# A selective-scan layer with a gated product chain: steps of side work moved by one or two states in the tables that place them

## The diff under test

Only numbers in the tables change: the state behind which a step stands moves by one or two. No instruction is added, removed or resized. The tables are read by these functions: `at` gives the step of a key for an item, `due` the items whose step stands at a state, and `has` says which items have the step at all (for instance, `e`, `eo` and `es` only those of the first chunk, `m` and `mo` only those of the second, `n` and `no` only those of the third).

```diff
--- before.py
+++ after.py
@@ -44,64 +44,64 @@
 MORE = [
     {"vs": (19,), "es": (19,), "zs": (19,), "uo": (13, 15), "d": (4, 5),
      "rl": (6, 7), "ex": (7, 8), "ln": (8, 10), "dd": (9, 10),
-     "e": (10, 11), "eo": (11, 12), "m": (10, 11), "mo": (11, 12),
-     "u": (12, 12), "z": (14, 15), "zo": (16, 16), "v": (16, 17),
+     "e": (10, 10), "eo": (11, 12), "m": (10, 11), "mo": (11, 12),
+     "u": (11, 12), "z": (14, 15), "zo": (17, 17), "v": (16, 17),
      "g": (16,)},
     {"vs": (19,), "es": (19,), "zs": (19,), "d": (4, 5), "rl": (6, 7),
      "ex": (7, 8), "ln": (8, 10), "dd": (9, 10), "m": (10, 11),
-     "mo": (11, 12), "u": (12, 12), "uo": (13, 14), "z": (14, 15),
-     "zo": (16, 16), "v": (16, 17), "g": (16,)},
-    {"vs": (19,), "es": (19,), "zs": (19,), "n": (10, 11), "no": (11, 12),
+     "mo": (12, 12), "u": (12, 12), "uo": (13, 14), "z": (14, 15),
+     "zo": (17, 17), "v": (16, 17), "g": (16,)},
+    {"vs": (19,), "es": (17,), "zs": (19,), "n": (10, 11), "no": (12, 12),
      "d": (4, 5), "rl": (6, 7), "ex": (7, 8), "ln": (8, 10), "dd": (9, 10),
-     "m": (10, 11), "mo": (11, 12), "u": (12, 12), "uo": (13, 14),
-     "z": (14, 15), "zo": (16, 16), "v": (16, 17), "g": (16,)},
-    {"g": (17,), "dd": (9, 12), "d": (4, 4)}]
+     "m": (10, 11), "mo": (11, 12), "u": (12, 12), "uo": (14, 15),
+     "z": (14, 14), "zo": (16, 16), "v": (16, 17), "g": (16,)},
+    {"g": (17,), "dd": (8, 11), "d": (4, 4)}]
 MNEXT = [
-    {"d": (6, 6), "rl": (7, 8), "ex": (8, 9), "ln": (9, 10), "dd": (10, 11),
-     "e": (5, 6), "eo": (6, 7), "m": (10, 11), "mo": (11, 12),
-     "u": (11, 12), "uo": (12, 13), "z": (4, 4), "zo": (5, 6),
-     "v": (13, 13), "vs": (17,), "es": (17,), "zs": (17,), "g": (16,),
-     "vo": (14, 14)},
+    {"d": (6, 6), "rl": (7, 8), "ex": (8, 10), "ln": (9, 10),
+     "dd": (10, 11), "e": (5, 6), "eo": (6, 7), "m": (10, 11),
+     "mo": (11, 12), "u": (11, 12), "uo": (12, 14), "z": (3, 4),
+     "zo": (4, 6), "v": (13, 13), "vs": (17,), "es": (17,), "zs": (17,),
+     "g": (15,), "vo": (14, 14)},
     {"rl": (8, 10), "g": (17,), "d": (6, 7), "ex": (8, 10), "ln": (9, 11),
-     "dd": (10, 12), "m": (10, 11), "mo": (11, 12), "u": (11, 12),
-     "uo": (12, 13), "z": (4, 4), "zo": (5, 6), "v": (13, 13), "vs": (17,),
+     "dd": (9, 11), "m": (9, 10), "mo": (11, 12), "u": (11, 12),
+     "uo": (12, 13), "z": (2, 2), "zo": (5, 6), "v": (13, 13), "vs": (17,),
      "zs": (17,), "vo": (14, 14)},
-    {"dd": (9, 10), "d": (6, 7), "rl": (8, 10), "ex": (8, 10),
+    {"dd": (9, 10), "d": (6, 7), "rl": (8, 10), "ex": (8, 11),
      "ln": (9, 11), "m": (10, 11), "mo": (11, 12), "u": (11, 12),
-     "uo": (12, 13), "z": (4, 4), "zo": (5, 6), "v": (13, 13), "vs": (17,),
-     "zs": (17,), "g": (16,), "vo": (14, 14)}]
+     "uo": (12, 13), "z": (4, 4), "zo": (5, 7), "v": (13, 13), "vs": (17,),
+     "zs": (17,), "g": (16,), "vo": (14, 15)}]
 MLAST = [
-    {"z": (12, 12), "zo": (14, 16), "d": (5, 6), "eo": (14, 14),
+    {"z": (12, 12), "zo": (14, 16), "d": (6, 7), "eo": (14, 14),
      "rl": (9, 10), "u": (-2, -1), "uo": (0, 0), "v": (0, 0), "vs": (1,),
      "x": (3,), "xo": (5,), "ex": (9, 10), "ln": (9, 10), "dd": (11, 12),
      "e": (14, 15), "m": (12, 13), "mo": (14, 15), "zs": (20,), "g": (16,),
      "es": (20,)},
     {"u": (-2, -1), "uo": (0, 0), "v": (0, 0), "vs": (1,), "x": (3,),
-     "xo": (5,), "d": (6, 7), "rl": (8, 9), "ex": (9, 10), "ln": (9, 10),
-     "dd": (11, 12), "e": (14, 15), "eo": (13, 14), "m": (12, 13),
-     "mo": (14, 15), "z": (14, 15), "zo": (16, 16), "zs": (20,), "g": (16,),
-     "es": (20,)},
-    {"v": (0, 1), "xo": (5,), "ex": (8, 10), "x": (4,), "zs": (20,),
-     "u": (-2, -1), "uo": (0, 0), "vs": (1,), "d": (6, 7), "rl": (8, 9),
+     "xo": (5,), "d": (6, 7), "rl": (9, 10), "ex": (9, 10), "ln": (9, 11),
+     "dd": (11, 12), "e": (15, 17), "eo": (13, 14), "m": (12, 12),
+     "mo": (14, 15), "z": (13, 14), "zo": (16, 18), "zs": (20,), "g": (16,),
+     "es": (19,)},
+    {"v": (0, 0), "xo": (5,), "ex": (8, 10), "x": (4,), "zs": (20,),
+     "u": (-1, -1), "uo": (0, 0), "vs": (1,), "d": (6, 6), "rl": (8, 9),
      "ln": (9, 10), "dd": (11, 12), "e": (14, 15), "eo": (13, 14),
      "m": (12, 13), "mo": (14, 15), "z": (14, 15), "zo": (16, 16),
-     "g": (16,), "es": (20,)}]
+     "g": (16,), "es": (21,)}]
 EARLY = (1, 2, 3, 4, 6, 7, 8, 9, 11, 12, 13, 14)
 OJ = {1: 2, 2: 2, 3: 1, 4: 2, 5: 1, 6: 2, 7: 2, 8: 1, 9: 2, 10: 1, 11: 2,
       12: 2, 13: 1, 14: 2, 15: 1}
 OUT = [
-    {"g": (17,), "d": (4, 5), "rl": (6, 7), "ex": (8, 9), "ln": (9, 10),
-     "dd": (11, 11), "f0": (12,), "c0": (15, 16), "f1": (12,),
+    {"g": (17,), "d": (4, 5), "rl": (6, 7), "ex": (8, 10), "ln": (9, 10),
+     "dd": (11, 11), "f0": (12,), "c0": (15, 16), "f1": (13,),
      "c1": (16, 17), "t": (1,)},
     {"g": (16,), "d": (6, 6), "rl": (8, 9), "ex": (8, 10), "ln": (9, 10),
      "dd": (10, 12), "f0": (12,), "c0": (15, 15), "t": (4,), "s0": (4,),
      "a0": (3, 4), "x0": (7,)},
     {"g": (16,), "d": (5, 5), "rl": (8, 9), "ex": (8, 10), "ln": (9, 11),
      "dd": (9, 11), "f0": (13,), "c0": (16, 17), "t": (4,), "s0": (0,),
-     "a0": (3, 4), "x0": (8,), "s1": (10,), "a1": (13, 13), "x1": (17,)},
-    {"g": (16,), "d": (5, 6), "rl": (8, 8), "ex": (8, 9), "ln": (8, 10),
+     "a0": (3, 4), "x0": (9,), "s1": (10,), "a1": (13, 13), "x1": (16,)},
+    {"g": (16,), "d": (4, 5), "rl": (8, 8), "ex": (8, 9), "ln": (8, 10),
      "dd": (9, 12), "f0": (11,), "c0": (13, 14), "f1": (13,),
-     "c1": (16, 16), "t": (4,), "s0": (1,), "a0": (4, 4), "x0": (9,)}]
+     "c1": (16, 16), "t": (4,), "s0": (1,), "a0": (4, 4), "x0": (8,)}]
 
 
 def kind_of(j):
```

## The computation

```python
xn = layernorm(layernorm(x)) * gamma + beta
u, z = split(xn @ in_proj_w)                 # 4096 x 1024 -> 2 x (4096 x 2048)
u = silu(causal_conv(u, conv_w) + conv_b)
Bm = (u @ x_proj_w)[..., 16:]
delta = softplus(u @ dt_proj_w + dt_proj_b)
for t in range(4096):                        # 2048 channels x 16 states
    h = h * exp(delta[t] * A) + (u[t] * delta[t]) * Bm[t]
    y[t] = h.sum(states)
y = (y + u * D) * silu(z)
s = y @ out_proj_w + residual
g = silu(tanh(layernorm(x) @ w1 @ w2 @ w3 + bias))
out = x + s * g
```

## Where the time went without the edit

| | before |
|---|---|
| median of 3 executions | 2913.92 us (2911.39 to 2947.67) |
| the profiled execution | 2912.9 us, span 2911.4 us |
| spans of the 8 cores | 2894.5 to 2911.4 us |
| VectorE busy | 2636.6 us (91%) |
| GpSimd busy | 2452.1 us (84%) |
| TensorE busy | 2315.2 us (80%) |
| ScalarE busy | 2071.1 us (71%) |
| chain of waits: VectorE / TensorE / issue / ScalarE | 30% / 27% / 18% / 17% |

### One profiled run, no edit

One profiled execution on the slowest core, in us unless ns is written; L12 is line 12 of the kernel. 1 busy time (PEld: TensorE's weight loads), 2 busy tenths in 40 slices (PEclk: granted clock), 3 DMA queues, 4 the chain that ended last, 5 costly groups with the idle time before them and its releaser, 6 DMA issues.

```text
span 2911.4 us, 37804 instructions; the slowest of 8 cores (2894.5 to 2911.4 us)
## 1 busy us (share of the span) xinstructions
PE 2315.2 (80%) x10048; PEld 949.8 (33%) x10048; DVE 2636.6 (91%) x1584; ACT 2071.1 (71%) x2703; POOL 2452.1 (84%) x846
## 2 busy tenths in 40 slices
PE   5876878777877788787887888888678788788879
PEld 3442333333332333333332333333223333333324
DVE  6858999999979999999979999999889999999992
ACT  5767777778767777777767777777666776676661
POOL 5769999998869888888868888888778898899882
PEclk9998999999998999999988999999888999999989
DMA  8776333344234322322133222221125432443345
GB/s 229 219 209 161 82 88 81 83 94 94 58 88 145 84 80 73 96 61 69 59 108 132 80 80 80 73 64 65 61 97 184 154 116 86 139 130 95 111 130 190
DMA packets 164981, 314.93 MB, mean 108 GB/s; under 512 B 77455, under 2 KB 79887, under 8 KB 163096
## 3 DMA queue, kind: packets, MB, share of 16 engines
q1 hardware_dynamic: 162776, 286.04, 31.0%
q0 software_dynamic: 2000, 26.48, 5.6%
HBM read 261.74 MB, written 101.59 MB: 125 GB/s over the span
## 4 chain that ended last, share of the span: by engine, by line
DVE 30%; PE 27%; issue 18%; ACT 17%; POOL 4%; DMA 3%; DVEq 1%; SPq 0%; ACTq 0%; POOLq 0%
DVE hb L1144 25%; PE psf L1517 9%; ACT psf L1365 8%; PE psf L1586 6%; POOL pbf L1875 4%; PE psf L1572 3%; PE psf L1621 2%; DVE dl L1107 2%; PE psf L1645 2%; ACT L1365 2%; PE psf L1536 2%; DVE yb L1120 2%; ACT uc L1271 1%; ACT zr L1250 1%; ACT sp L1315 1%
## 5 line engine op out<-in xcount | busy, mean ns | idle before, releaser
L1875 POOL TENSOR_TENSOR pbf<-wu,brep 128x2048 bf16<-128x2048 bf16 x511 | 2073.0, 4068 | 249.5 <-DVE hb L1144 233.3
L1144 DVE TENSOR_TENSOR_SCAN hb<-psf,hst,pbf 128x1024 bf16<-128x1024 f32 x768 | 1746.4, 2331 | 83.3 <-ACT psf L1365 80.4
L1365 ACT ACTIVATE psf<-dl,aneg 128x1024 f32<-128x1024 f32 x1024 | 1133.6, 1113 | 403.7 <-DVE hb L1144 397.6
L1586 PE MATMUL psf<-hb,idb 128*128 128x512 bf16 x2048 | 586.0, 417 | 356.7 <-DVE hb L1144 355.6
L1572 PE MATMUL psf<-uc,wdt 128*128 128x512 bf16 x2032 | 506.4, 412 | 146.7 <-ACT uc L1271 98.2
L1144 DVE TENSOR_TENSOR_SCAN hb<-psf,pbf 128x1024 bf16<-128x1024 f32 x256 | 567.2, 2270 | 51.7 <-ACT psf L1365 34.6
L1586 PEld LDWEIGHTS psf<-hb,idb 128*128 128x128 bf16 x2048 | 186.5, 104 | 716.4 <-issue 605.3
L1517 PE MATMUL psf<-xh,win 128*128 128x512 bf16 x1536 | 365.4, 387 | 7.1 <-ACT uc L1271 7.1
L1572 PEld LDWEIGHTS psf<-uc,wdt 128*128 128x128 bf16 x2032 | 208.5, 104 | 438.6 <-issue 245.9
L1536 PE MATMUL psf<-upre,cdg 128*128 128x512 bf16 x1024 | 232.4, 379 | 0.0
L1517 PEld LDWEIGHTS psf<-xh,win 128*128 128x128 bf16 x1536 | 152.1, 99 | 199.5 <-issue 34.5
(11 more groups left out here) (121 smaller groups left out, 1851.9 us busy)
## 6 DMA issues: line engine op xcount, KB each, us to landing
wdt<-wdt_sp SPq DMA_DIRECT2D x64, 512.0 KB, 4.3
win<-win_sp SPq DMA_DIRECT2D x48, 512.0 KB, 3.5
lnx<-x_tm SPq DMA_DIRECT2D x38, 512.0 KB, 4.6
brep<-b_sp SPq DMA_DIRECT2D x32, 512.0 KB, 7.0
yb_sp<-yb SPq DMA_DIRECT2D x63, 256.0 KB, 3.5
out_tm<-lnx SPq DMA_DIRECT2D x26, 512.0 KB, 5.7
cdg<-cd_sp SPq DMA_DIRECT2D x48, 256.0 KB, 3.0
sz_sp<-zr SPq DMA_DIRECT2D x48, 256.0 KB, 2.8
```

Source lines behind the costliest of these rows:

```text
L1144: h.tensor_tensor_scan(hb[:, m % 8, :], decays(m), pbf[:, m // 2 % 3, s % 2, :], 0.0 if c == 0 else hst[:, j, s:s + 1], ALU.mult, ALU.add) ...
L1365: h.activation(decays(m), dl[:, q % 2, :], AF.Exp, scale=aneg[:, q % NJ, s:s + 1]).then_inc(a_da, 1)
L1586: x = h.matmul(yps[:, p * HT:(p + 1) * HT], idb[:], hb[:, m % 8, p * HT:(p + 1) * HT], start=(s == 0), stop=False)
L1875: h.tensor_tensor(pbf[:, m // 2 % 3], wu[:, q % 2, None, :].broadcast_to([128, 2, TS]), brep[:, 2 * k:2 * k + 2, :], ALU.mult).then_inc(g_ ...
```

## On the chip

Change in run time: -0.49%.

| | before | after |
|---|---|---|
| median of 19 executions each, in the same series | 2911.39 us | 2899.37 us |
| ratio after / before | | 0.9951, 95% interval 0.9932 to 0.9969 |
| profiled execution: span of the slowest core, mean of the eight spans | 2911.4, 2901.8 us | 2901.9, 2888.3 us |
| VectorE busy on that core | 2636.6 us | 2634.5 us |

A forecast was written before the change was run, and what follows sets the result against it. The prediction took VectorE, running the 1024 scans in order, to set the pace. From 2913.9 us it subtracted 5, 4 and 3 us to reach 2901.9 us, and predicted 2902 us, range 2878 to 2926 us.

The forecast's parts named there:

- 5 us in the first chunk's ordinary items: First chunk's ordinary items: moving the z product's second half from state 11 to 10 regains a third of 15 us, 5 us.
- nothing in the second and third chunks': Second and third chunks' steady items: only 0.8 us idle in 40, so moving z copies, products and u copies gains nothing.
- 4 us at the chunk ends: Chunk ends: windows lose 10.3 or 10.7 us, but few moved steps take work off ScalarE's line; 4 us net gain.
- 3 us in the last chunk: Last chunk's sixth item: loses 5.1 us in a window; its kind gets the dt product one state earlier, gaining 3 us.
- only VectorE's waits could change: Whole kernel: no work altered, so only VectorE's idle time can change; 115.0 us of it on scans awaiting ScalarE decays.
- the gate at state 15 must wait for its sum: Chunk ends: the gate at state 15 must wait for its own sum; counted within the 4 us net there.
- The rival that did not come: z copies at state 17: 1.1 us lost in each of some 30 items, 2946.9 us; slower by over 2% got 0.04.

## Looking back

### Why the total was right, and its terms were not

The prediction summed four terms: 5 us in the first chunk's ordinary items, nothing in the second and third chunks', 4 us at the chunk ends, 3 us in the last chunk; 12 us in all. The trace gives 2.5, 0.2 and 3.9, 6.4 (2.1 and 5.6 less 1.3) and 0.6 us lost: 12.4 us between the first scan and the last. The total was met because two terms were too large and two too small; that is luck, and the range of 24 us to either side also held the case of no change at all.

**Right: only VectorE's waits could change.** The scans take 2.33 us as before, and VectorE is busy 2634.5 us instead of 2636.6. What fell is its waiting for decays, and a few places hold most of it. Five of the 39 changed entries, run alone, took 9.4 us off the scans: the z product and its copies in item 14 of the first chunk, the last step of delta in item 14 of the second, the u copies in the third chunk's ordinary items and delta's product in its item 15. All the other moves of the chunk ends and of the third chunk's table took 0.3 us off.

**The main cause: at the second chunk's end (items 14 and 15 of its 16) the last step of delta stands one scan earlier.** Item 14 fell from 51.2 us (50.6 to 51.9 on the eight cores) to 46.9 us (45.0 to 47.9) with the whole change, and to 46.0 us (44.5 to 47.8) where this was the only move at that end; with the others there but without it, it took 52.1 us (51.3 to 53.4). Read the chain of the kernel before (timeline: start, duration, engine, line, what was done, idle before and its releaser):

```profile
1459.81 0.73 DVE L1107 SCALAR_TENSOR_TENSOR dl<-psf,prm,sp 128x512 f32<-128x512 f32 x1
1460.68 3.57 PE L1608 MATMUL psf<-lnx,ze 128*128 128x512 bf16 x8 [5.39 <-DVE dl L1107]
...
1464.35 0.60 ACT L1379 ACTIVATE lnx<-psf 128x512 bf16<-128x512 f32 x1 [7.18 <-PE psf L1608]
...
1466.82 1.11 ACT L1365 ACTIVATE psf<-dl,aneg 128x1024 f32<-128x1024 f32 x1
...
1468.10 2.35 DVE L1144 TENSOR_TENSOR_SCAN hb<-psf,hst,pbf 128x1024 bf16<-128x1024 f32 x1 [7.57 <-ACT psf L1365]
```

Delta's last step (line 1107) stands behind scan 12 and is what empties the PSUM bank. TensorE's product for the second branch (1608) waits 5.39 us for the bank. ScalarE stands at the copy of that product (1379) for 7.18 us, and the decay (1365) that the next scan needs comes behind the copy in ScalarE's stream (and behind a copy of u's product, 1.28 us more of waiting, not shown). So VectorE waits 7.57 us for work that a VectorE instruction of 0.73 us has held up. The same chain with delta's step, and nothing else at that end, one scan earlier:

```profile
1451.12 0.73 DVE L1107 SCALAR_TENSOR_TENSOR dl<-psf,prm,sp 128x512 f32<-128x512 f32 x1
...
1451.99 3.48 PE L1608 MATMUL psf<-lnx,ze 128*128 128x512 bf16 x8 [2.50 <-DVE dl L1107]
...
1455.56 0.60 ACT L1379 ACTIVATE lnx<-psf 128x512 bf16<-128x512 f32 x1 [4.21 <-PE psf L1608]
...
1457.88 1.11 ACT L1365 ACTIVATE psf<-dl,aneg 128x1024 f32<-128x1024 f32 x1
...
1459.17 2.35 DVE L1144 TENSOR_TENSOR_SCAN hb<-psf,hst,pbf 128x1024 bf16<-128x1024 f32 x1 [5.06 <-ACT psf L1365]
```

The three waits shrink to 2.50, 4.21 and 5.06 us on this core, and VectorE's two smaller waits ahead of them, 1.80 and 0.57 us before, are gone. The prediction gave the three chunk ends 4 us together, because few moves there take work off ScalarE's line. That step failed: at this end what counted was which step frees a PSUM bank, on whichever engine it runs. Another 1.6 us came from the item after it (45.1 to 43.5 us), whose relu stands one state later: in the trace before it stood in ScalarE's stream ahead of a decay and waited 2.09 us for delta's product. This was not isolated from the other moves of that item.

**Wrong: "the ordinary items of the third chunk gain nothing".** One steady window of the second chunk was taken for all. Items 0 and 13 of the third chunk have no product of the second branch between their delta and their u product, and there VectorE waited 2.03 us at state 14 (before scan 14 of the item's scans 0 to 15). Before:

```profile
1552.03 5.97 PE L1517 MATMUL psf<-xh,win 128*128 128x512 bf16 x16
...
1555.74 0.60 ACT L1210 ACTIVATE upre<-psf 128x512 bf16<-128x512 f32 x1 [3.23 <-PE psf L1517]
1556.24 1.11 ACT L1365 ACTIVATE psf<-dl,aneg 128x1024 f32<-128x1024 f32 x1
1557.59 2.35 DVE L1144 TENSOR_TENSOR_SCAN hb<-psf,hst,pbf 128x1024 bf16<-128x1024 f32 x1 [2.03 <-ACT psf L1365]
```

and with the u copies one state later, in a kernel with neither the z product of these items nor their other steps moved:

```profile
1539.80 9.07 DVE L1144 TENSOR_TENSOR_SCAN hb<-psf,hst,pbf 128x1024 bf16<-128x1024 f32 x4
...
1544.48 1.12 ACT L1365 ACTIVATE psf<-dl,aneg 128x1024 f32<-128x1024 f32 x1 [1.00 <-DVE hb L1144]
...
1546.81 0.60 ACT L1210 ACTIVATE upre<-psf 128x512 bf16<-128x512 f32 x1 [1.08 <-PE psf L1517]
```

The copy (1210) used to hold the decay up for 3.23 us; now the decay goes first, and the four scans run in 9.07 us without a wait. With the whole change the third chunk's items 0 to 13 became 3.9 us shorter, although the item behind the first gave 0.9 us back (40.7 after 39.8 us).

**Mis-sized and put on the wrong step: the first chunk.** The prediction read 1.1 us of lost time in each item from the difference of two windows (39.20 less 38.09 us busy) and gave a third of it to z's product. z's product moved alone changed 0.1 us in 14 items: the product waits for delta behind scan 10 wherever it stands. u's product moved alone gave the whole 2.7 us. ScalarE before, and with u's product moved (same view):

```profile
301.02 0.60 ACT L1210 ACTIVATE upre<-psf 128x512 bf16<-128x512 f32 x1 [0.80 <-PE psf L1517]
301.52 1.11 ACT L1365 ACTIVATE psf<-dl,aneg 128x1024 f32<-128x1024 f32 x1
302.92 1.12 ACT L1365 ACTIVATE psf<-dl,aneg 128x1024 f32<-128x1024 f32 x1 [0.29 <-DVE hb L1144]
```

```profile
296.21 0.60 ACT L1210 ACTIVATE upre<-psf 128x512 bf16<-128x512 f32 x1
296.83 1.12 ACT L1365 ACTIVATE psf<-dl,aneg 128x1024 f32<-128x1024 f32 x1
...
299.01 1.12 ACT L1365 ACTIVATE psf<-dl,aneg 128x1024 f32<-128x1024 f32 x1 [1.06 <-DVE hb L1144]
```

The wait of 0.80 us is gone and ScalarE has 1.06 us to spare for the decay behind it, where it had 0.29; the item gains 0.15 us, for that is all that VectorE lost there. The 1.1 us were elsewhere, at state 4, where no step was moved. After the change as before it:

```profile
349.74 1.28 ACT L1243 ACT_TABLE_LOAD   x1
351.03 1.06 ACT L1243 ACTIVATE szr<-ze 128x1024 bf16<-128x1024 f32 x1
352.00 1.25 ACT L1271 ACTIVATE uc<-psf,prm 128x512 bf16<-128x512 f32 x2
...
353.14 1.05 ACT L1250 ACTIVATE zr<-zr 128x1024 bf16<-128x1024 f32 x1
354.21 1.28 ACT L1365 ACT_TABLE_LOAD   x1
355.50 2.15 ACT L1365 ACTIVATE psf<-dl,aneg 128x1024 f32<-128x1024 f32 x2
357.30 2.29 DVE L1144 TENSOR_TENSOR_SCAN hb<-psf,pbf 128x1024 bf16<-128x1024 f32 x1 [2.23 <-ACT psf L1365]
```

Three silus in a row (the middle one in two halves) between two table loads hold the decays for 5.8 us (349.74 to 355.50), and VectorE waits 2.23 us; in most items of the first chunk 1.86 us. The second chunk's items have one silu fewer there (no z of the own chunk) and wait 0.80 us. That is the 1.1 us. The Trainium skill, page "ScalarE: Activation LUTs", section "What ACT_TABLE_LOAD costs", gives 1283 ns for a load, which the 1.28 us here agree with, and a drain of 1380 ns on top; in these rows the silu starts 0.01 us behind the load, and the measurement decides.

**Wrong: the last chunk.** The 3 us came from one window with 5.1 us of idle time on the core that the page shows, read as a property of the sixth item. It was that core's chance: before, this item took 44.1 us on that core, 44.2 on one other and 41.6 to 42.8 us on the six others; after, 44.0 to 44.4 us on three cores and 41.7 to 42.1 us on five. In the five long ones the 32 matmuls of delta's product take 9.73 to 9.95 us, in the eleven others 8.36 to 9.52 us. The last chunk as a whole is 0.6 us longer in the mean, so no gain shows.

**The first end: 2.1 us.** Where the z product and its copies were the only moves at that end, item 14 fell from 47.9 to 46.1 us in the mean. With all the other moves of the end and without these, it rose to 50.1 us and item 15 fell from 45.8 to 42.7 us, 0.8 us less for the two. The prediction's remark that the gate at state 15 must wait for its sum holds: it waits 1.41 us on all eight cores. But the gate's own 1.2 us then no longer stand in the next item, where a wait at state 2 also fell, from 6.04 to 3.85 us; which of the moves did that was not tried.

**Not foreseen: the third end became 1.3 us longer.** In its item 15 delta's product for the second half, one state earlier, removed a wait of 2.31 us, and a wait at state 2 grew from 3.84 to 4.83 us. Its item 14 took 41.9 us before on seven cores and 46.3 us on the eighth; after the change 41.6 us on one core and 44.6 to 44.9 us on seven. The two lengths come with two clocks of TensorE (last section). Which move put more cores on the longer one was not tried.

**The rival that did not come.** The strongest way to slower was the z copies at state 17, where ScalarE also copies the scan's last values, with 1.1 us lost in each of some 30 items. The second chunk's ordinary items take 39.26 us before and after: ScalarE has time to spare in these states, and the copies fill it: in the item that was read, a decay now goes first after a wait of 1.12 us for VectorE, the two copies follow in 1.06 us, and the next decays wait 0.03 us for VectorE instead of 0.29 us. In the first chunk u's product alone gave the whole gain, so the copies changed nothing that shows.

**Left open.** The parts' times are too close to settle the sum by time alone: with those five entries alone the kernel took 2903.95 us beside 2910.57 (ratio 0.9971 to 0.9994), with the ordinary items' tables alone 2908.25 us (0.997 to 1.003). What is said of single places rests on the traces of one execution each, on eight cores. The six moves in the last chunk's table were in no run but the whole change. The five changed entries that are never looked up were not run by themselves.

### What to carry to other kernels

With in-order engines, follow a wait of the pacing engine back past the engine that released it: here VectorE waited for ScalarE, which waited for TensorE, which waited for a PSUM bank that VectorE itself was to empty, and moving that 0.7 us instruction one scan earlier took off more than any other move. An instruction with a long wait should stand behind, not ahead of, the short one that the pacing engine needs next. Before a loss in one window is multiplied by a count, look at the same item on the other cores and at the items that have other work, and find the state at which the loss sits.

### What the runs showed of the hardware

A wait of TensorE can cost more than its length, because the granted clock can be lower behind it. In the kernel before, the second branch's first product and, after 5.39 us without work, its second one (from:to, length, then busy us of TensorE, its weight loads, VectorE, ScalarE and GpSimd, then TensorE's granted clock, DMA share, GB/s):

```profile
1452.90:1454.90 2.00, 2.00 (x10) 0.91 (x10) 0.28 (x1) 1.55 (x2) 1.25 (x1) 1.00 0.03 8
1460.60:1464.30 3.70, 3.62 (x9) 1.31 (x10) 0.00 (x0) 0.00 (x0) 3.36 (x2) 0.50 0.00 0
```

The granted clock is 1.00 (2.4 GHz) in the first and 0.50 (1.2 GHz) in the second, and eight matmuls take 1.89 and 3.57 us. With the wait cut to 2.50 us the eight still took 3.48 us. The Trainium skill, page "TensorE: Matmul & The Clock Gate", section "Part 1: The HAM clock gate", names these two levels and idleness as what brings the lower one, and these two rows agree.

But an equal wait is not always followed by the lower clock, and the length of a whole item goes with it. In item 14 of the third chunk TensorE sums 14 matmuls behind a wait of 2.06 us. In one execution of the kernel before, two cores with the same program and the same wait (a line of the timeline, then the window):

```profile
2100.16 3.18 PE L1586 MATMUL psf<-hb,idb 128*128 128x512 bf16 x14 [2.06 <-DVE hb L1144]
2100.15:2103.35 3.20, 3.19 (x15) 1.48 (x16) 3.20 (x2) 1.25 (x3) 2.78 (x2) 1.00 0.00 0
```

```profile
2086.88 4.87 PE L1586 MATMUL psf<-hb,idb 128*128 128x512 bf16 x14 [2.06 <-DVE hb L1144]
2086.87:2091.77 4.90, 4.89 (x15) 1.86 (x16) 4.90 (x3) 2.57 (x5) 4.48 (x2) 0.65 0.00 0
```

The first core's item takes 41.9 us, the second's 46.3 us. In the eight kernels that were run, eight cores each, these sums take 4.87 us in 17 items and 3.18 us in 47; the first take 44.6 to 46.3 us, but for one of 42.2 us, the others 40.5 to 42.6 us. After the change seven of eight cores are among the first, and that is why the third end became longer.

So moves that share no step can still depend on each other. In the last item of the third chunk delta's product for both halves starts some 2.5 us after TensorE last worked. With the chunk ends' moves alone, and then with the whole change, 3.64 us at the same place among the scans:

```profile
2134.78:2138.42 3.64, 3.64 (x11) 1.39 (x11) 3.64 (x3) 2.52 (x4) 3.21 (x2) 0.64 0.26 78
```

```profile
2127.65:2131.29 3.64, 3.64 (x18) 1.66 (x17) 3.64 (x3) 2.52 (x4) 3.21 (x2) 1.00 0.05 14
```

The clock is 0.64 in the first and 1.00 in the second; the product takes 8.54 us (31 of its 32 matmuls are on record) against 7.07 us, and only the slower one makes a scan wait (1.45 us at state 8, on all eight cores). The table of that item is the same in both kernels, so moves elsewhere decided at which clock the product ran; which ones was not tried.
